# A GpSimd layernorm root moved to three engines, pair sums moved into transposes, and a new slot table

## The edit

The inverse root of the variance is taken in four steps: POOL forms the two sums as before, ACT takes ln, exp(-0.5 ln) and a square, DVE makes one Newton step in two operations, and POOL waits for that before it uses the result. The four weighted pairs get buffers of their own, and PE sums them by sixteen transposes that accumulate in PSUM where four transposes followed POOL's three additions. The expert weights take three operations instead of four. Weighing (DVE) and picking (PE) may run a slot further ahead at the places that two tables give. A table preload on ACT is left out where the next slot needs the other table, decays are made five slots ahead and not six, and nearly all slot tables have other numbers.

```diff
-AHEAD = 6
+WEIGH_AT = (2, 2, 2, 2, 2, 2, 2, 2, 2, 2, 2, 2, 2, 1, 1, 1, 1, 1, 1, 1, 1, 1, 1, 1, 1, 1, 1, 1, 1, 1, 1, 1)
+PICK_AT = (1, 1, 1, 1, 1, 1, 1, 1, 1, 1, 1, 1, 1, 1, 0, 0, 0, 0, 0, 0, 1, 1, 0, 0, 0, 0, 0, 0, 0, 0, 1, 1)
+AHEAD = 5
...
-CONV = {"mid": [32 * q - 152 for q in range(NCH)],
-        "first": [-187, -171, -155, -139, 1, 15, 32]}
...
+CONV = {"mid": [32 * q - 152 for q in range(NCH)], "first": [-184, -168, -151, -134, 0, 15, 33]}
...
-STEP_AT = {'fetch_xw': -27, 'x': -20, 'silu_u': -20, 'dt': -17, 'soft_in': -17, 'bb': -12, 'copy_bb': -11, 'cc': -10, 'copy_cc': -9, 'z': -5, 'soft_le': -17, 'soft_ym': -17, 'soft_log': -15, 'soft_dt': -14, 'part0': -14, 'part1': -12, 'part2': -3, 'put_dt': -10, 'spread0': -5, 'spread1': -2, 'spread2': -2, 'spread3': 1, 'skip': 8, 'gather0': 9, 'gather1': 13, 'gather2': 15, 'gather3': 19, 'gate': 19, 'out_proj': 21, 'add_out': 21}
+STEP_AT = {'fetch_xw': -28, 'x': -20, 'silu_u': -20, 'dt': -17, 'soft_in': -17, 'bb': -14, 'copy_bb': -14, 'cc': -9, 'copy_cc': -9, 'z': -5, 'soft_le': -16, 'soft_ym': -16, 'soft_log': -16, 'soft_dt': -16, 'part0': -13, 'part1': -10, 'part2': -10, 'put_dt': -9, 'spread0': -6, 'spread1': -3, 'spread2': 0, 'spread3': 0, 'skip': 8, 'gather0': 9, 'gather1': 12, 'gather2': 16, 'gather3': 19, 'gate': 19, 'out_proj': 22, 'add_out': 21}
-DOWN_AT = (5, 7, 12, 15)
-PAIR_AT = (3, 7, 12, 14)
...
-A_AT = {'cut': -11, 'second': -11, 'put0': -9, 'rem1': -9, 'split1': -7, 'put1': -6, 'rem2': -8, 'split2': -6, 'put2': -4, 'arrange': -1, 'x_in': 12, 'paths': 15, 'mean': 16, 'square': 18, 'var': 18, 'power': 18, 'scaled': 21, 'normed': 22, 'norm_T': 25, 'keep_xn': 26}
+A_AT = {'cut': -9, 'second': -11, 'put0': -6, 'rem1': -12, 'split1': -8, 'put1': -7, 'rem2': -9, 'split2': -7, 'put2': -7, 'arrange': -1, 'x_in': 9, 'paths': 16, 'mean': 16, 'square': 18, 'var': 19, 'power': 16, 'root': 22, 'refine': 22, 'scaled': 21, 'normed': 21, 'norm_T': 25, 'keep_xn': 24}
...
-E_AT = {'mean': 1, 'square': 2, 'var': 2, 'power': 4, 'normed': 4, 'tokens_T': 9, 'logits': 10, 'compare': 12, 'places': 13, 'lead': 13, 'ask': 16, 'weigh': 19, 'share': 19, 'weights': 21, 'weight_parts': 21, 'parts': 25, 'fold': 49, 'out': 53}
+E_AT = {'mean': -1, 'square': 1, 'var': 1, 'power': 0, 'root': 3, 'refine': 3, 'normed': 2, 'tokens_T': 8, 'logits': 10, 'compare': 10, 'places': 12, 'lead': 13, 'ask': 14, 'weigh': 18, 'share': 18, 'weights': 16, 'weight_parts': 17, 'parts': 27, 'fold': 47, 'out': 51}
...
-                        after(ye_sum, adds((of, PAIRS - 1)))
-                        for j in range(KT):
-                            last = TR(out[0:TT, j * 128:(j + 1) * 128], yw[:, side(of), j * TT:(j + 1) * TT],
-                                      ident[:, :])
+                        after(ye_dve, upto("E", "down", (of, PAIRS - 1)))
+                        for i in range(PAIRS):
+                            for j in range(KT):
+                                last = MM(out[0:TT, j * 128:(j + 1) * 128], yw[:, i, j * TT:(j + 1) * TT],
+                                          ident[:, :], is_transpose=True, start=(i == 0 and j == 0),
+                                          stop=(i == PAIRS - 1 and j == KT - 1), skip_group_check=True)
...
-                    if 0 <= n < END:
-                        pick_du(n)
+                    while picked[0] <= min(n + PICK_AT[n % 32], END - 1):
+                        pick_du(picked[0])
+                        picked[0] += 1
...
+                def root(q, r, summed, count, ready):
+                    act.wait_ge(summed, count)
+                    A.activation(r[:, 0], q[:, 0].rearrange("p a k -> p (a k)"), ACT.Ln).then_inc(act_ch, 1)
+                    links[0] += 1
+                    act.wait_ge(act_ch, links[0])
+                    A.activation(r[:, 1], r[:, 0], ACT.Exp, scale=-0.5).then_inc(act_ch, 1)
+                    links[0] += 1
+                    act.wait_ge(act_ch, links[0])
+                    A.activation(r[:, 2], r[:, 1], ACT.Square).then_inc(ready, 1)
...
+                def silu_at(n):
+                    return bool(list(steps_at(n, "silu_u")) + list(steps_at(n - 1, "z")))
...
-                    if silu or n - 3 in starts:
+                    if (silu or n - 3 in starts) and not (silu_at(n + 1) or n + 1 in starts):
                         A.preload_act_table_set("natural_log_exp_and_others")
-                    if silu:
+                    if silu and n + 1 not in starts:
                         decays_to(n + AHEAD)
...
+                def weigh_to(n):
+                    while weighed[0] <= min(n, END - 1):
+                        weigh_b(weighed[0])
+                        weighed[0] += 1
...
+                def refine(q, r, ready, count, inverse):
+                    dve.wait_ge(ready, count)
+                    link(V.scalar_tensor_tensor(r[:, 2], q[:, 0].rearrange("p a k -> p (a k)"), -0.5, r[:, 2],
+                                                ALU.mult, ALU.mult))
+                    V.scalar_tensor_tensor(q[:, 1].rearrange("p a k -> p (a k)"), r[:, 2], 1.5, r[:, 1],
+                                           ALU.add, ALU.mult).then_inc(inverse, 1)
...
-                    if i:
-                        after(ye_sum, adds((it, 1) if i == 3 else (back(it), 4 - i)))
-                    out = yw[:, side(it), :] if i == 0 else yw[:, 2 + i % 2, :]
-                    V.scalar_tensor_tensor(out, ps[AB][:, 0:CH], be2[:, i:i + 1], wb[:, i, :], ALU.add, ALU.mult)\
+                    after(m_ps, misc_made("fold", back(it)))
+                    V.scalar_tensor_tensor(yw[:, i, :], ps[AB][:, 0:CH], be2[:, i:i + 1], wb[:, i, :], ALU.add, ALU.mult)\
                         .then_inc(ye_dve, 1)
...
-                    if 0 <= n + 1 < END:
-                        weigh_b(n + 1)
+                    weigh_to(n + WEIGH_AT[n % 32])
...
-                def power(st, q, known, count):
+                def power(st, q, known, count, summed):
                     pool.wait_ge(known, count)
-                    P_.tensor_scalar(q[:, 0, 0, :], st[:, 2, :], LN_EPS, None, ALU.add).then_inc(p_ch, 1)
-                    links[0] += 1
-                    link(P_.tensor_scalar(q[:, 0, 1, :], st[:, 2, :], 1.0 + LN_EPS, LN_EPS ** 2, ALU.mult, ALU.add))
-                    link(P_.tensor_tensor(q[:, 1].rearrange("p a k -> p (a k)"),
-                                          q[:, 0].rearrange("p a k -> p (a k)"),
-                                          half_pow[0:TT, 0:2 * KT], ALU.pow))
+                    P_.tensor_scalar(q[:, 0, 0, :], st[:, 2, :], LN_EPS, None, ALU.add).then_inc(summed, 1)
+                    P_.tensor_scalar(q[:, 0, 1, :], st[:, 2, :], 1.0 + LN_EPS, LN_EPS ** 2, ALU.mult, ALU.add)\
+                        .then_inc(summed, 1)
...
+                    pool.wait_ge(x_inv, upto("A", "refine", it))
...
+                    pool.wait_ge(x_inv, upto("A", "refine", it))
...
+                    pool.wait_ge(d_inv, upto("E", "refine", it))
...
-                    link(P_.tensor_tensor(l1[:, 6, :], l1[:, 4, :], l1[:, 5, :], ALU.mult))
-                    link(P_.tensor_tensor(lg[:, 2], lg[:, 2], bc_last(l1[:, 5, :], EX), ALU.mult))
-                    link(P_.tensor_tensor(lg[:, 3], lg[:, 3], bc_last(l1[:, 6, :], EX), ALU.mult))
-                    link(P_.tensor_tensor(wgt[:, :, :], lg[:, 2], lg[:, 3], ALU.add))
+                    link(P_.tensor_tensor(lg[:, 3], lg[:, 3], bc_last(l1[:, 4, :], EX), ALU.mult))
+                    link(P_.tensor_tensor(lg[:, 2], lg[:, 2], lg[:, 3], ALU.add))
+                    link(P_.tensor_tensor(wgt[:, :, :], lg[:, 2], bc_last(l1[:, 5, :], EX), ALU.mult))
...
-                def add_pair(it, i):
-                    pool.wait_ge(ye_dve, upto("E", "down", (it, i)))
-                    after(ye_sum, adds((it, i)) - 1)
-                    P_.tensor_tensor(yw[:, side(it), :], yw[:, side(it), :], yw[:, 2 + i % 2, :], ALU.add)\
-                        .then_inc(ye_sum, 1)
...
-                    for it, i in now("E", "down", n - 1):
-                        if i:
-                            add_pair(it, i)
```

More of the change, by code:

```diff
@@ L60 @@
+ROWS_IN = {"mid": [-187, -176, -170, -146, -120, -91, -49], "first": [-233, -224, -223, -220, -220, -211, -211]}
+TOKENS = {"mid": [32 * q + 160 for q in range(NCH)], "late": [32 * q + 160 for q in range(NCH)], "last": [144, 160, 176, 191, 208, 225, 242]}
 LAST = NB * STEPS
 END = NB * G
-STEP_AT = {'fetch_xw': -27, 'x': -20, 'silu_u': -20, 'dt': -17, 'soft_in': -17, 'bb': -12, 'copy_bb': -11, 'cc': -10, 'copy_cc': -9, 'z': -5, 'soft_le': -17, 'soft_ym': -17, 'soft_log': -15, 'soft_dt': -14, 'part0': -14, 'part1': -12, 'part2': -3, 'put_dt': -10, 'spread0': -5, 'spread1': -2, 'spread2': -2, 'spread3': 1, 'skip': 8, 'gather0': 9, 'gather1': 13, 'gather2': 15, 'gather3': 19, 'gate': 19, 'out_proj': 21, 'add_out': 21}
```

(50 more changed lines are left out.)

## The program it belongs to

```python
x = relu(paths(x).sum(axis=0) + x)               # 1x1, 3x3, 1x1 convolutions in 32 paths
t = _to_tokens(x)
t = t + _L1_attn_ref(_ln_t(t), ...)              # layernorm of a layernorm, then two scans over tokens
t = t + _L1_ffn_ref(_ln_t(t), ...)

def _ln_t(v, eps=1e-05):
    m = jnp.mean(v, axis=-1, keepdims=True)
    s = jnp.var(v, axis=-1, keepdims=True)
    return (v - m) / jnp.sqrt(s + eps)

# _core in the attention: a second layernorm, a scan forward and one backward
xn = (x - mu) / jnp.sqrt(var + 1e-05) * ln_gamma + ln_beta
y_fwd = _mamba(xn, *fp)                          # 16 states: h = dA * h + dt * B * x ; y = sum(h * C)
y_bwd = jnp.flip(_mamba(jnp.flip(xn, 1), *bp), 1)

# the experts
h = gelu(einsum('end,edh->enh', xn * ln_g + ln_b, W1) + b1)
y = einsum('enh,ehd->end', h, W2) + b2
out = (weights[:, :, None] * sel).sum(axis=1)    # the best two of eight, weighted
```

## Where the time went without the edit

| | before |
|---|---|
| median of three runs, us | 4688.11 |
| the profiled execution's own time, us | 4684.43 |
| its span in the trace, us | 4682.6 |
| granted TensorE clock, mean | 0.97 |
| PE busy | 4196.8 us, 90% |
| POOL busy | 3928.5 us, 84% |
| DVE busy | 3816.2 us, 81% |
| ACT busy | 3309.7 us, 71% |
| table loads at L965 (ACT) | 225, 288.7 us |
| chain that ended last | PE 42%, DVE 16%, POOL 15%, issue 12%, DMA 6%, ACT 6% |

### One profiled run, no edit

One profiled execution on the slowest core, in us unless ns is written; L12 is line 12 of the kernel. 1 busy time (PEld: TensorE's weight loads), 2 busy tenths in 40 slices (PEclk: granted clock), 3 DMA queues, 4 the chain that ended last, 5 costly groups with the idle time before them and its releaser, 6 DMA issues.

```text
span 4682.6 us, 69811 instructions
## 1 busy us (share of the span) xinstructions
PE 4196.8 (90%) x21206; PEld 1770.6 (38%) x21206; DVE 3816.2 (81%) x5673; ACT 3309.7 (71%) x5382; POOL 3928.5 (84%) x5162
## 2 busy tenths in 40 slices
PE   3578889999999999999999999999999999998897
PEld 1233334343434343434343433343433343333332
DVE  2288888888889898888888988888888888888782
ACT  1455566877777777777777777777777777776675
POOL 1378888889888989898988898989898989898882
PEclk9799899999999999999999999999999999999998
DMA  3456665666656666666666666565666666655430
GB/s 81 108 129 159 156 148 133 148 142 144 138 134 152 144 143 138 144 143 145 139 141 143 146 137 148 134 153 137 147 138 144 143 142 141 137 121 118 99 79 5
DMA packets 255529, 623.06 MB, mean 133 GB/s; under 512 B 105268, under 2 KB 170676, under 8 KB 255028
## 3 DMA queue, kind: packets, MB, share of 16 engines
q1 hardware_dynamic: 255156, 618.60, 57.5%
HBM read 540.85 MB, written 77.65 MB: 132 GB/s over the span
## 4 chain that ended last, share of the span: by engine, by line
PE 42%; DVE 16%; POOL 15%; issue 12%; DMA 6%; ACT 6%; SPq 0%; DVEq 0%; POOLq 0%; ACTq 0%
PE ps L679 10%; PE ps L743 8%; DVE hs L1014 6%; POOL hc L1169 6%; DVE ps L1004 5%; DMA dtb<-dt_scratch 4%; PE ps L692 4%; PE ps L814 3%; PE ps L720 3%; ACT hg L893 2%; PE ps L803 2%; PE ps L737 1%; POOL h L1209 1%; PE ps L727 1%; DVE acc L1036 1%
## 5 line engine op out<-in xcount | busy, mean ns | idle before, releaser
L1169 POOL TENSOR_TENSOR hc<-hs,cb 128x448 f32<-128x448 f32 x1792 | 2030.5, 1140 | 397.6 <-PE ps L692 210.0
L1014 DVE TENSOR_TENSOR_SCAN hs<-dtb,state,ps 128x448 f32<-128x448 f32 x1536 | 1754.3, 1142 | 88.3 <-DVE ps L1004 3.4
L1004 DVE TENSOR_TENSOR ps<-ps,bb 128x448 f32<-128x448 f32 x1792 | 1101.2, 615 | 483.9 <-PE ps L679 479.0
L851 ACT ACTIVATE dtb<-dtb,decay 128x448 f32<-128x448 f32 x1792 | 1094.2, 660 | 139.9 <-DMA dtb<-dt_scratch 137.9
L679 PE MATMUL ps<-dux,pick 128*128 128x448 bf16 x3584 | 1030.1, 369 | 40.9 <-DVE hs L1014 33.5
L893 ACT ACTIVATE hg<-ps,be 128x448 f32<-128x448 f32 x896 | 524.5, 632 | 409.4 <-PE ps L743 409.2
L679 PE MATMUL ps<-duz,pick 128*128 128x448 bf16 x1792 | 639.0, 357 | 0.0
L743 PE MATMUL ps<-xn,we 64*128 64x448 f32 x1792 | 574.1, 594 | 8.7 <-ACT hg L893 5.3
L679 PEld LDWEIGHTS ps<-dux,pick 128*128 128x128 bf16 x3584 | 289.9, 100 | 710.0 <-issue 445.2
L692 PE MATMUL ps<-hc,gather 128*32 128x448 f32 x3584 | 440.3, 560 | 0.0
L882 ACT ACTIVATE rz<-ps,bnb 128x448 f32<-128x448 f32 x448 | 281.2, 628 | 224.0 <-PE ps L727 223.8
(11 more groups left out here) (173 smaller groups left out, 6106.7 us busy)
## 6 DMA issues: line engine op xcount, KB each, us to landing
dtb<-dt_scratch SPq DMA_DIRECT2D x448, 896.0 KB, 6.6
slab<-h_scratch SPq DMA_DIRECT2D x168, 290.0 KB, 8.1
dt_scratch<-sp SPq DMA_DIRECT2D x112, 224.0 KB, 1.9
h_scratch<-h2p SPq DMA_DIRECT2D x168, 112.0 KB
h<-h_scratch SPq DMA_DIRECT2D x56, 336.0 KB, 4.3
h_scratch<-h1s SPq DMA_DIRECT2D x56, 232.0 KB, 2.2
xw<-xn_scratch SPq DMA_DIRECT2D x112, 112.8 KB, 2.8
xw<-xn_scratch SPq DMA_DIRECT2D x112, 112.5 KB, 3.9
```

The source lines that it names most:

```text
L851: A.activation(a, a, ACT.Exp, scale=decay[k % 2][:, i:i + 1]).then_inc(a_ok, 1)
L1004: V.tensor_tensor(bank, bank, bb[:, k % 2, :], ALU.mult).then_inc(bu_ok, 1)
L1014: V.tensor_tensor_scan(rev(hs[:, n % RH, :], d), rev(dtb[i // 4][:, i % 4, :], d), rev(bank, d), state[:, d, i:i + 1] if k % STEPS >= 2 el ...
L1169: P_.tensor_tensor(hc[:, n % 8, :], hs[:, n % RH, :], cb[:, k % 2, :], ALU.mult).then_inc(hc_ok, 1)
```

## Measured

The edit cost 1.7% of the run time.

The kernel after takes 4763.08 us (median of four runs, 4762.41 to 4775.35); beside it the kernel before took 4685.20. The ratio is 1.0167, with a 95% interval of 1.0135 to 1.0199: 78 us slower, where 78 us faster had been forecast. Of all the executions told here one, of the kernel with the old code and the tables of both ends put back, was in a slow state (5995.97 us at a granted clock of 0.648, where its others had 0.962 to 0.964) and is left out of its time.

What follows compares the result with a forecast made beforehand. The prediction took the relay of a slot across PE, DVE and POOL, with side jobs in front, as the bound. Of at most some 170 us it took a little under half: 4688 - 78 = 4610 us, range 4490 to 4720.

Steps and rivals of the forecast that it cites:

- the 170 us: Whole kernel: the most that could be won if PE's busy share, rising from 94% to about 96%, were all real work.
- POOL's relief of 6.8 us per chunk: Two powers and three adds of a chunk leave POOL: 6.8 us per chunk, 378 us over 56 chunks.
- Twelve more transposes: On PE, twelve added transposes per chunk at 0.15 us: 1.8 us per chunk, 101 us in all.
- The root as a relay over three engines: Per chunk, ScalarE gets six tiny activations and DVE four tiny operations; no size in time was given.
- POOL meets its wait for the variance at slot 16: POOL waits three slots before DVE's slot 19 for the variance; claimed free only while POOL runs that far behind.
- Weighing and picking ahead: Weighing two slots ahead in thirteen of 32 slots, and picking ahead, act on DVE's 51.4 us per seven chunks.
- The table load per chunk that goes: ScalarE drops at least one of its table loads of 1.28 us per chunk.
- The way to the other side: PE is the true bound, transposes paid in full, POOL waits for gathers: about 4790 us; slower by over 0.5%: 0.17.

## Afterwards

### Why the prediction was wrong

**The main cause of the 78 us is the new schedule: laid on the old code it costs as much as the whole change.** With the power, the pair additions and the four transposes all put back, and only the schedule kept (slot tables, look-ahead of weighing and picking, decays five ahead, preload rule, the last sums of a chunk earlier on DVE, three weight operations for four), the kernel took 4767 us against 4677 of before on the same chip, a ratio of 1.0194 (1.0177 to 1.0211); the whole change has 1.0167 (1.0135 to 1.0199). The prediction priced the arithmetic and put the tables at nothing, without a reason: this is the step that failed first. By the ratios the schedule is worth +91 us and the new arithmetic on top of it 13 us less, inside the intervals, where the forecast had 0 and 78 less.

In the trace of the kernel with the schedule alone the loss is 24 us up to scan 224 of the 1792, 11 us in the 1312 scans of the middle and 48 us in the last 96 (there is one scan per slot, and the middle is scans 224 to 1536). With the last image's old expert tables put back in it (and those of the first image and of the input rows) these last 96 took 249.7 us for 293.6, so nearly all of the 48 us come with the last image's tables. Which entries do the rest wasn't isolated, nor tables from look-ahead.

That the new arithmetic comes out near nothing is a balance, and in part luck. After loses 44 us in the middle, where the schedule alone loses 11. With the root alone put back on POOL the middle took 3203 us, for 3233 in after and 3201 with the schedule alone: there the root relay costs some 30 us (one profiled execution each). Against the schedule alone after is 6 us shorter up to scan 224 and 20 us shorter in the last 96 scans.

**The forecast's gain, a little under half of the 170 us that PE seemed to leave free for POOL's relief of 6.8 us per chunk: wrong.** POOL's busy time fell by 372 us as counted. The gain isn't there: in 500 us of the middle PE was busy 469 us and DVE 433, as before, while POOL went from 451 to 401. On one and the same schedule, without and with the new code, POOL's wait for scans went from 12.7 to 48.6 us per seven chunks and its wait for the split of the second convolution from 2.9 to 14.2, 47 us in these two, as much as seven times 6.8. What POOL shed it then waited. In the waits of before PE and ACT waited for POOL 11.5 us per seven chunks in all (5.5, 4.3 and 1.7), where DVE waited 51.4 for PE: so little could be won there directly.

**Twelve more transposes cost PE 1.8 us per chunk: too high, and on this schedule not a loss.** They went from 4.2 to 13.7 us per seven chunks, 1.4 us per chunk more, since each new one adds 0.11 us. With the additions back on POOL and the transposes gone the kernel was 29 us slower than after; with the root on POOL in both, the transposes moved the ratio from 1.0194 to 1.0164, inside its intervals.

**The root as a relay over three engines: named, and given no price.** Its two DVE steps take 8.6 us per seven chunks (one of them 0.4 us for eight columns), 1.2 us per chunk on an engine in the scan chain. Beside POOL's additions the relay moved the ratio from 1.0194 to 1.0242, beside the transposes from 1.0164 to 1.0167. In the middle both pairs agree: 1.03 and 0.73 us more per 32 scans with it, though POOL sheds 3.3 us. That the DVE time is the reason fits the size but wasn't isolated. On the old tables, with the transposes and with the pairs' sum in a slot where it blocks a shared PSUM bank, the relay with an early power came to 183 us.

**POOL meets its wait for the variance at slot 16, DVE's slot for it is 19, free only while POOL runs that far behind: the wait was seen, and what it costs misjudged.** The wait is real, 3.9 us per chunk, and it comes with the schedule: with the old code on the new tables it is 27.8 us per seven chunks, with the new code 27.5. But with the power moved behind the variance, the wait vanished and the kernel went from 4763 to 4850 us. The early slot lets POOL make its sums the moment they can be made; at 20 they stand behind four products, and ACT waits 12.1 us per seven chunks for them where it had waited none. The Trainium skill says, in "PSUM — Partial Sum Buffer", section "Engine vs sequencer instructions", that the queues of ScalarE, VectorE and GpSimdE are strict FIFO. The traces agree in that each of the three stood at one item with later work listed behind it: POOL 27.5 us at the variance, and with the power moved ACT 12.1 us at POOL's sums and DVE 3.6 at ACT's result.

**Weighing and picking ahead would act on DVE's 51.4 us of waiting for picks: it went the other way,** to 62.1 us after, and 60.3 with the old code on the new schedule.

**The table load per chunk that goes:** right. The 28 loads at one line of ACT became 21 per seven chunks, 1.28 us each; what that is worth in time wasn't isolated. The Trainium skill gives 1283 ns for a switch between sets in "ScalarE activation tables: per-element evaluation and per-set limits", section "What a function is on this engine"; the trace agrees, with a mean of 1283 ns for the loads of this line before and after.

**The way to the other side (PE the true bound, its transposes paid in full, POOL waiting for gathers) named 4790 us,** 27 us off, but by a mechanism that isn't there, so its nearness is luck: POOL's wait for gathers fell from 23.3 to 4.2 us, and removing the transposes made the kernel slower.

What stays open: whether the new code would gain on well-placed old tables, and with it whether the loss is the schedule's in any order or only when it is laid down first. Three kernels with new code on the old tables took 4958, 5141 and 5342 us, all with the fold (the transposes that sum the four expert pairs) in a slot where it blocks a PSUM bank that the steps' products share (ACT waited some 50 us per seven chunks for dt, one of these products, in each) and at lower granted clocks, 0.947, 0.934 and 0.92 against 0.97. Also open is the end of after: the last image's old expert tables gave 44 us in the last 96 scans with the old code and nothing with the new.

### What to carry to other kernels

Before work is taken off a busy engine, look for who waits for that engine: here the waits of PE and ACT for POOL came to 11.5 us in seven chunks, and 372 us less work on it bought next to nothing. In this statically slotted kernel the tables were the larger part of the change: one entry moved by four slots made it 87 us slower, and four entries of a side stage 72 us in one pair of traces. So a change of code and tables together should be forecast as two, and run as two. A wait seen in a trace, on an engine that works in program order, isn't a cost until the run that removes it is faster.

### What the runs showed of the hardware that was not expected

Sixteen accumulating fp32 transposes of 128x128 into one bank took 1.96 us back to back, and four took 0.6 (4.2 us for seven times four), so 0.11 us for each further one, though the mean of a single one reads 0.276 us in its group. A DVE operation on eight columns took 167 ns on average in one line, and 404 and 482 ns in the two groups of the line before it (the one that reads what POOL and ACT had written); why wasn't tested. The power on 112x8 took 1.67 us on POOL, and the ln, exp, square and two DVE steps that replace it sum to about 1.2 us of busy time (3 x 0.21, then 0.40 and 0.17), spread over two engines that the scans need.
